# Routing of the last mixture of experts moved into the attention ahead of it, by groups of tiles

## The diff under test

The separate stage is gone. The tiles of the last attention are cut into five groups (8, 8, 6, 5 and 5 tiles). For the first four groups the statistics, normalisation, transposes, router products, choice of the expert, counts, places and scatters are put into the attention's loop, one step for each of the five tiles that follow the group (`due(t, lag)`); the last group is routed after the loop, and so are the scatters of the last ten tiles. Each expert has a region of 32 blocks in the table, so that a group's places don't depend on later groups. The table is filled with blank rows during the first layer's attention. A row now carries the unnormalised x, its mean, its reciprocal deviation, its gate and its token number as an integer. There are 39 slots; the row buffers are a ring of eight in place of four. VectorE normalises a slot's rows ahead of their transpose, and behind the second product it adds b2 and then applies the gate and adds x. GpSimd scatters the sum straight into the output; rows whose number is out of bounds are dropped. The second table, the final load, the update and the store are gone.

```diff
--- before.py
+++ after.py
+        self.table = nc.dram_tensor("expert_rows", [BLOCKS * P, ROW], F32, kind="Internal").ap()
...
+E3, F3 = 8, 512
+CAPACITY = TOK // P
+MEAN, RSTD, GATE, OWNER, ROW = D, D + 1, D + 2, D + 3, D + 4
+SLOTS = E3 - 1 + CAPACITY
+BLOCKS = E3 * CAPACITY + 8
+ROUTED = ((0, 8), (8, 16), (16, 22), (22, 27), (27, 32))
+WIDE = 8
+RING = 8
...
+def blank_rows(sp, k):
+    table = k.table.rearrange("(j p) d -> p j d", p=P)
+    sp.wait_ge(k.blank_ready, 2)
+    for e in range(E3):
+        n = BLOCKS // E3
+        sp.dma_start(table[:, e * n:(e + 1) * n, :],
+                     k.blank[:, :].rearrange("p (a d) -> p a d", a=1).to_broadcast([P, n, ROW])).then_inc(
+                         k.table_blank, 16)
+    sp.wait_ge(k.table_blank, 16 * E3)
...
+    def moments_vector(self, dve, link, g):
+        k, (a, b) = self.k, ROUTED[g]
+        n = b - a
+        me, mo = k.stats[:, a:b, 1], k.stats[:, a:b, 4]
+        mean, dif, var = self.sent[:, a:b, MEAN], self.dif[:, 0:n], self.var[:, 0:n]
...
+    def root_scalar(self, act, g):
+        a, b = ROUTED[g]
...
+        act.activation(self.dev[:, 0:b - a], self.var[:, 0:b - a], ACT.Sqrt, bias=self.k.eps[:, 0:1]).then_inc(
+            self.root_ready, 1)
+    def normalise_vector(self, dve, link, g):
+        a, b = ROUTED[g]
+        dve.wait_ge(self.root_ready, g + 1)
+        link(dve.reciprocal(self.sent[:, a:b, RSTD], self.dev[:, 0:b - a]))
+        after(dve, self.rows_turned, g)
+        for t in range(a, b):
+            last = dve.tensor_scalar(self.xn[:, t - a, :], self.sent[:, t, 0:D], self.sent[:, t, MEAN:MEAN + 1],
+                                     self.sent[:, t, RSTD:RSTD + 1], ALU.subtract, ALU.mult)
+        last.then_inc(self.rows_ready, 1)
+    def turn_tensor(self, pe, g):
+        a, b = ROUTED[g]
+        pe.wait_ge(self.rows_ready, g + 1)
+        for j in range(b - a):
+            last = pe.transpose(self.a.T[:, j // 4, j % 4 * P:(j % 4 + 1) * P], self.xn[:, j, :], self.k.ident[:, :])
+        last.then_inc(self.rows_turned, 1)
...
+    def score_tensor(self, pe, g, bank):
+        a, b = ROUTED[g]
+        pe.wait_ge(self.k.load_odd, self.loaded)
+        pe.wait_ge(self.rowsT_ready, g + 1)
+        for j in range(b - a):
+            last = pe.matmul(self.a.T[:, bank, j * E3:(j + 1) * E3], self.xnT[:, j, :], self.wr, start=True,
+                             stop=True)
+        last.then_inc(self.routed, 1)
...
+    def count_tensor(self, pe, g):
+        n = WIDE * E3
+        pe.wait_ge(self.chosen, g + 1)
+        hot = self.hot[:, :, :].rearrange("p t e -> p (t e)")
+        pe.matmul(self.a.T[:, 0, 0:n], self.before[:, :], hot, start=True, stop=True)
+        pe.matmul(self.a.T[:, 1, 0:n], self.k.ones[:, :], hot, start=True, stop=True).then_inc(self.counted, 1)
...
+    def place_vector(self, dve, link, g):
+        a, b = ROUTED[g]
+        n = b - a
...
+    def send_gpsimd(self, pool, t, g):
+        pool.wait_ge(self.placed, g + 1)
+        pool.wait_ge(self.gated, g + 1)
+        at = bass.IndirectOffsetOnAxis(ap=self.index[:, t:t + 1], axis=0)
+        pool.indirect_dma_start(self.k.table, at, self.sent[:, t, :], None).then_inc(self.scattered, 16)
...
+        sp.wait_ge(self.slots_ready, 1)
+        sp.wait_ge(self.scattered, 16 * TILES)
+        for j in range(SLOTS):
+            block = sp.value_load(self.slots_index[0:1, 1, j:j + 1], min_val=0, max_val=BLOCKS - 1)
+            after(sp, self.sent_out[j % RING], j // RING * 16)
+            sp.dma_start(self.rows[j % RING], by_block[:, bass.ds(block, 1), :].rearrange(
+                "p a d -> p (a d)")).then_inc(self.rows_in[j % RING], 16)
+        for s in range(RING):
+            sp.wait_ge(self.sent_out[s], 16 * len(range(s, SLOTS, RING)))
...
+    def vector(self, dve, link):
+        k, last = self.k, len(ROUTED) - 1
+        self.moments_vector(dve, link, last)
+        for g in range(last):
+            if ROUTED[g][1] + 5 >= TILES:
+                self.place_vector(dve, link, g)
+        self.normalise_vector(dve, link, last)
+        self.score_vector(dve, last, 1)
+        self.choose_vector(dve, link, last)
+        self.counts_vector(dve, link, last)
+        self.place_vector(dve, link, last)
+        self.slots_vector(dve, link)
...
+        def normalise_row(j):
+            row = self.rows[j % RING]
+            dve.wait_ge(self.rows_in[j % RING], (j // RING + 1) * 16)
+            after(dve, self.row_turned, j - 1)
+            dve.tensor_scalar(self.xs[j % 2], row[:, 0:D], row[:, MEAN:MEAN + 1], row[:, RSTD:RSTD + 1],
+                              ALU.subtract, ALU.mult).then_inc(self.xs_ready, 1)
...
+        def finish(j):
+            e = self.expert_of(dve, j)
+            row, result = self.rows[j % RING], self.result[j % 4]
+            dve.wait_ge(self.down_done, j + 1)
+            if j >= 4:
+                dve.wait_ge(self.sent_out[(j - 4) % RING], ((j - 4) // RING + 1) * 16)
+            dve.tensor_tensor(result, k.ps[2][:, j % 2, 0:D],
+                              self.b2[:, bass.ds(e, 1), :].rearrange("p a d -> p (a d)"), ALU.add).then_inc(
+                                  self.y_ready, 1)
+            dve.wait_ge(self.y_ready, j + 1)
+            dve.scalar_tensor_tensor(result, result, row[:, GATE:GATE + 1], row[:, 0:D], ALU.mult,
+                                     ALU.add).then_inc(self.result_ready, 1)
+        for j in range(3):
+            normalise_row(j)
+        bias(0)
+        normalise_row(3)
+        bias(1)
+        for j in range(SLOTS):
+            if j + 2 < SLOTS:
+                bias(j + 2)
+            if j + 4 < SLOTS:
+                normalise_row(j + 4)
+            finish(j)
+    def gpsimd(self, pool):
+        def send_back(j):
+            pool.wait_ge(self.result_ready, j + 1)
+            to = bass.IndirectOffsetOnAxis(ap=self.rows[j % RING][:, OWNER:ROW].bitcast(I32), axis=0)
+            pool.indirect_dma_start(self.out, to, self.result[j % 4], None, bounds_check=TOK - 1,
+                                    oob_is_err=False).then_inc(self.sent_out[j % RING], 16)
+        for j in range(SLOTS):
+            send_back(j)
...
@@ -335,6 +837,12 @@
                 pe.wait_ge(a.prob_ready, t + 1)
                 after(pe, a.probT_ready, t)
                 pe.wait_ge(a.xnT_ready, min((t + 6) // 2, GROUPS))
+                if due(t, 3) is not None:
+                    pe.wait_ge(rt.rowsT_ready, due(t, 3) + 1)
+                if due(t, 4) is not None:
+                    pe.wait_ge(rt.score_ready, due(t, 4) + 1)
+                if due(t, 5) is not None:
+                    pe.wait_ge(rt.counts_read, due(t, 5) + 1)
                 for p in range(PAIRS):
                     last = pe.transpose(a.T[:, p // 4, (p % 4) * P:(p % 4 + 1) * P],
...
                     pe.wait_ge(a.probT_ready, t + 1)
                     turn_xn((t + 5) // 2)
+                if due(t, 2) is not None:
+                    pe.wait_ge(a.probT_ready, t + 1)
+                    rt.turn_tensor(pe, due(t, 2))
+                if due(t, 3) is not None:
+                    pe.wait_ge(a.probT_ready, t + 1)
+                    rt.score_tensor(pe, due(t, 3), spare_bank(t))
+                if due(t, 4) is not None:
+                    pe.wait_ge(a.probT_ready, t + 1)
+                    rt.count_tensor(pe, due(t, 4))
                 if t + 1 < TILES:
...
+                if due(t, 1) is not None:
+                    rt.root_scalar(act, due(t, 1))
...
+                if due(t, 2) is not None:
+                    rt.copy_scalar(act, due(t, 2))
+                if due(t, 4) is not None:
+                    rt.exp_scalar(act, due(t, 4))
...
+                new = k.x[:, t, :] if rt is None else rt.sent[:, t, 0:D]
+                dve.tensor_tensor(new, k.x[:, t, :], a.out, ALU.add).then_inc(a.updated, 1)
                 dve.wait_ge(a.updated, t + 1)
-                dve.bn_stats(k.stats[:, t, :], k.x[:, t, :]).then_inc(a.stats_done, 1)
+                dve.bn_stats(k.stats[:, t, :], new).then_inc(a.stats_done, 1)
 
...
+                if due(t, 1) is not None:
+                    rt.moments_vector(dve, link, due(t, 1))
+                if due(t, 2) is not None:
+                    rt.normalise_vector(dve, link, due(t, 2))
+                if due(t, 4) is not None:
+                    rt.choose_vector(dve, link, due(t, 4))
+                if due(t, 5) is not None:
+                    rt.place_vector(dve, link, due(t, 5))
...
+                if due(t, 5) is not None:
+                    pool.wait_ge(k.table_blank, 16 * E3)
+                for lag in (5, 6):
+                    g = due(t, lag)
+                    if g is not None:
+                        for u in range(*ROUTED[g])[(lag - 5) * 4:(lag - 4) * 4]:
+                            rt.send_gpsimd(pool, u, g)
+            if rt is not None:
+                for g, (first, end) in enumerate(ROUTED):
```

(108 more changed lines are left out.)

486 lines of the change are left out of this document (266 added, 220 removed).

## The computation

```python
x = x + L3_xattn(layernorm(x), ctx_768, Wq, Wk, Wv, Wo, bo)      # 16 heads of 64
# L3_ffn: B, S, D, F, E = 64, 64, 128, 512, 8; top one of eight experts
xn = layernorm(x)
logits = xn @ Wr + br
idx, gate = argmax(logits), softmax(logits)[argmax(logits)]
for ei in range(8):
    h = gelu(xn @ W1[ei] + b1[ei])
    out += (h @ W2[ei] + b2[ei]) * (gate * (idx == ei))
x = x + out
```

## Where the time went without the edit

| | |
|---|---|
| time, median of 3 runs (lowest to highest) | 1916.92 us (1914.87 to 1921.66) |
| the profiled execution: time, span | 1917.91 us, 1916.2 us |
| granted TensorE clock, mean | 0.897 |
| busy share: PE / DVE / ACT / POOL | 81% / 63% / 41% / 21% |
| bias add of the slots (VectorE, 40 times) | 691 ns each, 75.4 us idle before them, ended by PE |
| row load of a slot (40 times) | 64.5 KB, 1.9 us from issue to landing, median |
| final load of results (4 times) and store of x (4 times) | 6.0 us and 3.5 us to landing |

### Its profile

The page is one execution under the profiler, slowest core; times in us unless marked ns, Lnnn a source line. Parts: engine busy times, 40 slices in busy tenths (PEclk is TensorE's granted clock), DMA queues, the critical chain, the costliest instruction groups (busy, mean ns, idle before and its releaser), DMA issues. The chain is left out here.

```text
span 1916.2 us, 47327 instructions
## 1 busy us (share of the span) xinstructions
PE 1554.9 (81%) x19231; PEld 1189.2 (62%) x19231; DVE 1200.8 (63%) x2575; ACT 778.5 (41%) x1278; POOL 399.6 (21%) x433
## 2 busy tenths in 40 slices
PE   5899999888357668889668996999689999994195
PEld 4677777643226358567535774888667777773195
DVE  3566666634776963679876886777646666665054
ACT  3444444331463734145411554222244444442063
POOL 0121221200013220222124220000212122222653
PEclk9999999989559769789879998999899999997598
DMA  9000000000000000010001000000020000004124
GB/s 207 2 2 2 3 2 2 3 22 0 13 1 1 1 7 1 1 38 3 2 3 41 2 2 1 1 0 0 12 78 3 2 3 2 3 2 67 54 66 126
DMA packets 58296, 37.38 MB, mean 20 GB/s; under 512 B 15762, under 2 KB 54900, under 8 KB 58100
## 3 DMA queue, kind: packets, MB, share of 16 engines
q1 hardware_dynamic: 55796, 29.82, 6.8%
q0 software_dynamic: 2304, 4.74, 0.7%
HBM read 25.08 MB, written 9.47 MB: 18 GB/s over the span
## 5 line engine op out<-in xcount | busy, mean ns | idle before, releaser
L293 PE MATMUL bank<-ctxT,even 96*128 96x256 f32 x512 | 126.2, 393 | 24.4 <-PEq L48 24.4
L811 PE MATMUL bank<-l2f_xnT,odd 128*128 (+1 forms) x512 | 132.9, 383 | 0.6 <-DVEq L2639 0.6
L310 PE MATMUL bank<-even,ctxT 96*64 96x512 f32 x512 | 124.0, 605 | 0.6 <-ACT l0x_q L421 0.3
L544 POOL TENSOR_TENSOR l0x_prob<-l0x_prob,l0x_share 128x1024 f32<-128x1024 f32 x32 | 60.9, 1904 | 296.7 <-DVE l0x_share L494 296.7
L293 PEld LDWEIGHTS bank<-ctxT,even 96*128 96x128 f32 x512 | 96.1, 198 | 37.7 <-issue 24.8
L544 POOL TENSOR_TENSOR l3x_prob<-l3x_prob,l3x_share 128x1024 f32<-128x1024 f32 x32 | 60.8, 1900 | 272.2 <-DVE l3x_share L494 272.2
L838 ACT ACTIVATE l2f_silu<-bank 128x256 f32<-128x256 f32 x128 | 49.0, 383 | 128.7 <-PE bank L811 128.7
L811 PEld LDWEIGHTS bank<-l2f_xnT,odd 128*128 128x128 f32 x512 | 88.3, 193 | 7.6 <-DVEq L2639 0.8
L826 PEld LDWEIGHTS bank<-odd,l2f_hidden 128*128 128x128 f32 x512 | 76.0, 193 | 19.3 <-DVE l2f_hidden L857 12.0
L826 PE MATMUL bank<-odd,l2f_hidden 128*128 128x128 f32 x512 | 80.3, 280 | 7.8 <-DVE l2f_hidden L857 7.7
L490 DVE TENSOR_REDUCE l0x_total<-l0x_prob 128x16 f32<-128x1024 f32 x32 | 39.0, 1220 | 67.3 <-ACT l0x_prob L430 67.3
(11 more groups left out here) (428 smaller groups left out, 3948.7 us busy)
## 6 DMA issues: line engine op xcount, KB each, us to landing
odd<-in_L_ffn_w SPq DMA_DIRECT2D x2, 1408.0 KB, 8.9
expert_rows<-l3f_blank SPq DMA_DIRECT2D x1, 2580.0 KB, 16.3
l3f_rows<-expert_rows SPq DMA_DIRECT2D x40, 64.5 KB, 1.9
odd<-in_L_ffn_W SPq DMA_DIRECT2D x10, 256.0 KB, 5.5
x<-in_x SPq DMA_DIRECT2D x4, 512.0 KB, 8.4
odd<-in_L_ffn_W SPq DMA_DIRECT2D x1, 2048.0 KB, 9.4
l3f_blank<-expert_results SPq DMA_DIRECT2D x4, 512.0 KB, 6.0
out_x<-x SPq DMA_DIRECT2D x4, 512.0 KB, 3.5
```

What stands on the lines that cost most here:

```text
L293: last = pe.matmul(ring[bank][:, e * GT:(e + 1) * GT], wk[:, p * P:(p + 1) * P], k.ctxT[0:C, g * GT:(g + 1) * GT], start=True, stop=True)
L310: last = pe.matmul(ring[b][r * SEQ:(r + 1) * SEQ, :], k.ctxT[0:C, at:at + SEQ], w[:, :, r, :], start=True, stop=True)
L544: pool.tensor_tensor(a.prob[u % 3][:, :, :], a.prob[u % 3][:, :, :], spread(a.share[u % 2][:, :], SEQ), ALU.mult).then_inc(a.prob_ready, 1)
L811: last = pe.matmul(out, self.up[:, e, c * P:(c + 1) * P], moving, start=True, stop=True)
```

## Timing with the edit

The edit saved 1.4% of the run time.

| | before | after |
|---|---|---|
| time, median (lowest to highest) | 1915.91 us (1914.87 to 1921.66) | 1888.82 us (1886.45 to 1892.36) |
| ratio, 95% interval | | 0.9857 (0.9837 to 0.9877) |
| the profiled execution: time, span | 1917.91 us, 1916.2 us | 1888.31 us, 1886.6 us |

A forecast was written before the change was run, and what follows sets the result against it. The prediction saw two limits: TensorE, busy all the time in the attention's loop, and the stage behind it, where nothing overlaps. Its sum was 1917 - 50 - 15 + 17 + 3 = 1872 us, 1854 to 1894 in 8 of 10 cases.

The forecast's parts named there:

- The main cause: Between the last attention and the first slot's result: first result some 35 us behind the attention instead of 84, 50 saved.
- The slots' term: Among the slots: VectorE's additions stay under the pace, the buffer ring gives 2.0 us a slot; 39 slots cost 3 more.
- the mechanism that the prediction named: Among the slots: a row buffer comes free only when its result has landed; about 8.1 us over four slots.
- The loop's term: In the last attention's loop: about 97 more TensorE records, 6 to 11 us, with waits for VectorE about 17 given back.
- the end's: Behind the last result: the end shrinks to one send and its landing, 0.96 + 2.2 and about 1; 15 us saved.

## Looking back

### Why the time fell by 27 us, and why it was forecast to fall by 45

**The main cause was forecast, with its size.** The kernel became faster because the routing of most tiles, and above all their scatters into the table, no longer stand between the last attention and the first slot. Before, 33 us went by with normalising, scoring and placing all tiles, and then GpSimd scattered 32 tiles, 1.23 us each, while TensorE was idle and VectorE and ScalarE nearly so (0.51 and 1.85 us busy in 39). After it, only the last group of five tiles is routed there, and five scatters follow its places. From the attention's last output product to the first slot's result it took 86.6 us before and 36.3 after: 50.3 us less, where 50 were forecast. The parts hold too: the last group's routing took 17.4 us, estimated at 17, and its scatters with the last landing 7.3, forecast at 8.5; from there to the first result it took 11.5, where 9 were put. With nothing changed but that all 32 scatters waited for the last group's places, the kernel took 1923.3 us, 34.5 more than the change, which is more than the whole gain. That shows the scatters' part; that the other 16 us come from the shorter routing is read from the traces alone.

The Trainium skill, "DMA: Bandwidth & Descriptors", section on the anatomy of one DMA on the GpSimd path, puts some 2.0 us of fixed cost on such a DMA. The trace is near it, with 2.26 us for the last scatter into the table, and that part stays exposed once.

**The slots' term was mis-sized: +16.5 us in place of +3.** The prediction said that VectorE's two new operations of 0.3 us fit under TensorE's pace of 1.91 us, and that the ring of row buffers, in which a buffer comes free only when its slot's result has landed, would make it 2.0 us. Each slot took 2.40 us. The failed step is that it asked how much VectorE has to do in a slot and not in which order. VectorE took its operations as the program lists them: it normalised the rows of slot j+4 right behind the bias add of slot j+2, and TensorE's next transpose waited for normalised rows while its following product stood behind that transpose. The first product 0.91, the bias add 0.69, normalising 0.41, the transpose 0.33 and the hops make one circle of 2.40 us. With normalising put ahead of the bias add, and no other edit, the slots took 2.14 us and the kernel 1879.7 us, 9.1 less; with a ring of 11 row buffers in place of 8, and the old order, 2.39 us and 1887.5 us, the same as the change. So the mechanism that the prediction named did not set the pace; the circle did.

**What remains above 1.91 us is mostly VectorE itself.** Once the order is turned, its 1.7 us of operations and the gaps of 0.2 to 0.5 us at its two register reads fill the slot: undisturbed slots took 2.09 us. With the order turned and one of the two reads kept in a register, undisturbed slots took 1.83 us, and the kernel 1872.3 us. The ring then began to show, with waits of up to 1.12 us for a row, and the mean was 2.03 us. With the order turned, both reads kept and 11 row buffers, the mean was 2.08 us and the time that of the order alone (1879.5 us against 1879.7). For the order alone 1872 us had been expected: that counted VectorE's operations and left out the reads.

**The fill was left out: +8 us here, 4 to 9 in all kernels with it.** The prediction took the fill of the table, 17.8 MB during the first layer's attention, to cost nothing, and did not name it. That attention took 8.3 us longer from its first output product to its last. In all six kernels with this fill the attention lost between 4.4 and 8.6 us. With 7.0 MB, which are through before its loop is under way, it ended at the time it had before the change, and the kernel took 1883.0 us, 5.9 less. The trace shows TensorE waiting 4.0 and 1.8 us with no releaser while the fill runs; in the first attention of the kernel before, such waits come to 0.2 us in the same stretch. That TensorE waits there for instructions is a reading of the traces: the wait stands at the same product in all six, in the middle of a group of 64, and ends 2.5 to 2.7 us after the start of a transfer on the queue that the trace calls instruction. No run changes that transfer alone, so the cause is not shown. The Trainium skill, "Runtime: NRT & Kernel Launch", section Instruction fetch mechanics, says that the sequencer fetches its next block of instructions through a DMA queue of its own and that this is mostly hidden. That fits the place of these waits; with the large fill running it would not have been hidden.

**The loop's term was too large, the end's too hopeful.** Routing in the saturated attention loop cost 8.8 us, where 17 were forecast. The forecast's own count of some 97 more operations of TensorE gave 6 to 11 us, and that held: the loop has 96 more, and TensorE was busy in it for 10.2 us longer. The waits for VectorE that were put on top did not come: 4.6 us in the whole loop, 4.9 before. With all 32 scatters held out of the loop it lasted as long (318.9 us against 318.3), so that the scatters in it are free. The end fell by 11.6 us in place of 15. The last result's send starts 1.2 us behind it, because GpSimd sends once each 1.3 us and the last results come closer together. From that send on 7.1 us pass to the end of the span, where the forecast counted 4.2. The last results have landed by 1881.7 us, where SyncE's waits for them end; what lasts longer is the DRAIN at the end of GpSimd's queue, 7.4 us from 1878.9 to 1886.3. Before, it took 7.8 us from 1896.8 on and lay beneath the loading and adding of the results. The forecast left it out; what the DRAIN waits for, no run here shows.

Together: 7.1 for what lies ahead of the last attention (the fill), 8.8 for its loop, -50.3, 16.5 for the slots and -11.6 for the end make -29.5, the difference of the two profiled spans but for rounding. That the time came within 17 us of the forecast is in part luck: the fill that was left out (+7.1) and the loop that was put too high (by 8.2) nearly cancel, and the slots' term, 13.5 too low, is most of what is left.

### What to carry to other kernels

When operations are added to an engine with idle time, lay out its queue for one turn of the loop beside the engine that sets the pace: an added operation between one engine's result and the other's next start can lengthen the circle that sets the pace, however idle the engine is on average (here VectorE was busy for 38.87 of 60 us, and taking 0.41 us of normalising out of the circle gave 0.26 us a slot). Place it where its engine would wait anyway, and count the register reads with the operations. Bulk fills that "run in the background" can have a price in the stage above them; compare that stage's own length before and after, not only the stage that was edited.

### What the runs showed of the hardware

Register reads of a value in SBUF took 0.30 us and the arithmetic on it 0.19 us on VectorE's queue. In the kernel before they cost nothing that can be seen, with VectorE busy for 30.16 of 60 us; once it had no room left, one of the two was worth 0.26 us in an undisturbed slot (2.09 and 1.83 us) and 0.1 us in the mean. A DMA fill of 274 GB/s, with no data in common with TensorE's work, came with an attention that was 4.4 to 8.6 us longer; a fill of 7.0 MB, through early, cost nothing that can be seen.
